# The transposes of P in the second attention: issued by ScalarE in place of SyncE

**Profile.** The page is one execution under the profiler, slowest core; times in us unless marked ns, Lnnn a source line. Parts: engine busy times, 40 slices in busy tenths (PEclk is TensorE's granted clock), DMA queues, the critical chain, the costliest instruction groups (busy, mean ns, idle before and its releaser), DMA issues. The chain is left out here.

```text
span 2492.5 us, 62559 instructions
## 1 busy us (share of the span) xinstructions
PE 2402.2 (96%) x23650; PEld 1648.3 (66%) x23650; DVE 1687.2 (68%) x4815; ACT 1481.4 (59%) x2353; POOL 252.7 (10%) x301
## 2 busy tenths in 40 slices
PE   7788999999999999999999999999999999999998
PEld 3343999999999999999744445454545444444443
DVE  7768999999999999999965233343334444454553
ACT  2348888888888888887533344344444444445442
POOL 0000000000000000000000021111112212332331
PEclk9889999999999999999999999999999999999999
DMA  7955474848383848463154165565776777888886
GB/s 209 286 145 123 132 188 117 209 126 211 124 206 123 200 131 196 135 140 110 31 143 94 56 146 137 130 154 134 160 162 155 172 176 187 198 200 216 207 206 146
DMA packets 753776, 393.75 MB, mean 158 GB/s; under 512 B 485800, under 2 KB 713648, under 8 KB 751536
## 3 DMA queue, kind: packets, MB, share of 16 engines
q1 hardware_dynamic: 749232, 382.91, 62.1%
q10 hardware_dynamic: 4352, 8.39, 1.1%
HBM read 182.46 MB, written 91.29 MB: 110 GB/s over the span
## 5 line engine op out<-in xcount | busy, mean ns | idle before, releaser
L957 PE MATMUL bank<-xs,mask 128*128 128x129 f16 (+1 forms) x16384 | 971.6, 220 | 22.8 <-DVE mask L1061 22.8
L957 PEld LDWEIGHTS bank<-xs,mask 128*128 128x128 bf16 x16384 | 953.0, 97 | 41.7 <-issue 30.0
L993 ACT ACTIVATE sign<-f2b,f 128x512 bf16<-128x512 f32 x1024 | 669.8, 713 | 155.0 <-DVE mask L1061 147.2
L1544 PE MATMUL bank<-v,pT 128*128 128x512 f16 x3072 | 694.0, 381 | 3.2 <-DMA pT<-low_row 3.2
L1061 DVE TENSOR_SCALAR mask<-sign,qm 128x512 bf16<-128x512 bf16 x2048 | 600.0, 346 | 12.1 <-PE bank L957 0.7
L1544 PEld LDWEIGHTS bank<-v,pT 128*128 128x128 f16 x3072 | 301.2, 98 | 340.3 <-issue 6.8
L1517 PE MATMUL bank<-hT 128*128 128x512 f16 (+3 forms) x1728 | 367.1, 362 | 2.7 <-PEq L1156 2.7
L1051 DVE TENSOR_TENSOR sign<-sign,aT 128x1024 bf16<-128x1024 bf16 x512 | 349.6, 683 | 7.3 <-ACT sign L993 7.3
L1642 DVE CUSTOM_DVE_ANT_0 pr<-bank,neg 128x512 f32<-128x512 f32 (+3 forms) x144 | 93.0, 646 | 342.8 <-PE bank L1517 342.5
L1579 ACT ACTIVATE e_row<-bank 128x512 f32<-128x512 f32 (+2 forms) x136 | 75.9, 558 | 407.6 <-DVE cmax L1642 407.5
L1664 DVE TENSOR_TENSOR low_row<-pr,high_row 128x1024 f16<-128x1024 f32 x128 | 162.9, 1273 | 224.2 <-ACT high_row L1600 224.1
(11 more groups left out here) (151 smaller groups left out, 1392.2 us busy)
## 6 DMA issues: line engine op xcount, KB each, us to landing
stage<-in_adj_dram SPq DMA_DIRECT2D x128, 512.0 KB, 4.3
adj_scratch<-row_bf SPq DMA_DIRECT2D x128, 256.0 KB, 2.6
neg<-adj_scratch SPq DMA_DIRECT2D x256, 128.0 KB, 2.6
e_scratch<-e_col SPq DMA_DIRECT2D x112, 256.0 KB, 2.3
x_in<-in_x_dram ACTq DMA_DIRECT2D x16, 512.0 KB, 5.5
y_scratch<-x_in SPq DMA_DIRECT2D x32, 256.0 KB, 4.3
f2b<-f_scratch SPq DMA_DIRECT2D x32, 256.0 KB, 4.4
y<-y_scratch SPq DMA_DIRECT2D x8, 1024.0 KB, 5.7
```

What stands on the lines that cost most here:

```text
L957: op = nc.tensor.matmul(slot(h % 2, i), mask[:, t4, br, it * P:(it + 1) * P], xs[:, h, bass.ds(q * 4 + t4, 1), br, pt, 0:XW].rearrange("p ...
L993: last = nc.scalar.activation(sign[:, q % 2 * 2 + u, j, :], f2b[:, h % 2, :], ACT.Sign, bias=k.f12[:, h, bass.ds(q * 4 + 2 * u + j, 1)])
L1544: last = nc.tensor.matmul(bank[6 + t % 2][:], pT[:, g // 2, a, g % 2 * 4 + j, :], v[:, b, g * 4 + j, :], start=(g == 0 and j == 0 and a == b),
```

**Timings so far.**

| what | before |
|---|---|
| time, median of three (lowest, highest) | 2498.29 us (2497.8, 2501.16) |
| the profiled execution: its time, its span | 2494.48 us, 2492.5 us |
| granted TensorE clock, mean | 0.988 |
| busy over the span | PE 96%, DVE 68%, ACT 59%, POOL 10% |
| second attention | about 1490 us to the end |
| one `exps` half (L1569), one `high` (L1600), one `low` (L1664) | 2092 ns, 1052 ns, 1273 ns |
| a table load of ScalarE ahead of `exps` or of the square root | 1.28 us, two per row tile |
| `e_row` copy (L1579), `e_col` copy (L1589) | 558 ns, 555 ns |
| one group of 12 `values` matmuls in the chain of waits | 2.59 us |
| ACT waiting for a transpose before `high`, whole stage | 145.8 us |

**Reference program.**

```python
node_att = softmax(x @ node_w, axis=0)
h = x @ edge_w
e = where(adj > 0, h @ h.T, NEG_BIG)         # 4096 x 4096, h @ h.T is symmetric
edge_att = softmax(e, axis=1)
y = adj * (node_att * edge_att) @ (x @ weight) + bias
x = layernorm(x + y)
```

**Patch.**

`turn_p` moves from SyncE's program to ScalarE's, with the same waits and the same two DMAs per quarter. In ScalarE's loop the four quarters of row tile t - 1 are issued at slots 2, 4, 6 and 8 of iteration t, while `high` stays at slots 0, 1, 5 and 7. In SyncE's program they stood at slots 1, 3, 5 and 7, behind that slot's mask loads and store, the last one also behind `rows`.

```diff
+TURN_AT = (2, 4, 6, 8)
...
         @block.sync
...
-            def turn_p(t, q):
-
-                sp.wait_ge(s["lo"], t * 4 + q + 1)
-                if t:
-                    sp.wait_ge(s["pv"], (t - 1) * NC + 2 * q + 2)
-                for a, part in enumerate((high_row, low_row)):
-                    sp.dma_start_transpose(pT[:, q, a, :, :], part[:, q % 2, :]).then_inc(pT_in[q], 16)
...
-                    if i % 2 and t:
-                        turn_p(t - 1, i // 2)
                     if i == 6 and t:
                         rows(t - 1)
-            for q in range(3):
-                turn_p(NT - 1, q)
             rows(NT - 1)
-            turn_p(NT - 1, 3)
...
         @block.scalar
...
+            def turn_p(t, q):
+
+                act.wait_ge(s["lo"], t * 4 + q + 1)
+                if t:
+                    act.wait_ge(s["pv"], (t - 1) * NC + 2 * q + 2)
+                for a, part in enumerate((high_row, low_row)):
+                    act.dma_start_transpose(pT[:, q, a, :, :], part[:, q % 2, :]).then_inc(pT_in[q], 16)
...
                     if i in HIGH_AT and t:
                         high(t - 1, HIGH_AT.index(i))
+                    if i in TURN_AT and t:
+                        turn_p(t - 1, TURN_AT.index(i))
```

**Forecast.** The prediction took TensorE to bound the second attention until about 2240 us, then SyncE's queue. It summed 2498 - 6 (late tiles) + 9 (tiles 12 to 23) = 2501 us, 8 times in 10 between 2479 and 2530 us.

**After the run.** Change in run time: +5.1%.

The changed kernel takes 2626.55 us (2623.01 to 2628.16), the kernel before 2498.9 us (2497.8 to 2501.16): 1.0506 times as long, 95% interval 1.0491 to 1.0521, or 128 us more. The profiled execution has a span of 2624.3 us; the kernel runs the same instructions as before (62559; ScalarE is busy 1481.3 us against 1481.4), in more time.

A forecast was written before the change was run, and what follows sets the result against it.

The forecast's parts named there:

- That SyncE would start the load of e sooner: In late row tiles, SyncE issues the load of e without the last transposes ahead of it, 2.7 us sooner.
- ScalarE's cycle would be about 26 us: Late row tiles: 11.5 us work, 10.3 us issues, plus waits; cycle from 26.9 to 26 us, about 6 us gained.
- The term for row tiles 12 to 23: The last turn delays the copy to e_row that TensorE wants: 0.8 us on each of 12 tiles, 9 us.
- The way to slower that was named: Issues meeting the load of e stay 3.75 us on ScalarE's path: 3 us more on last 9 tiles, 2528 us.

**Why the prediction was wrong.**

The prediction was 2501 us, no real change, in a range from 2479 to 2530 us; measured were 2626.55 us. The main cause of the loss: the DMA transposes of the last quarter of P stand in ScalarE's in-order program ahead of the next row tile's exponential, and the second of them is held for 4.1 to 7.1 us there in 18 row tiles, as the load of e is released in the same moment and is in flight. With only that last turn given back to SyncE the kernel took 2503.1 us, 123 of 128 us less; with all eight transposes left on ScalarE, but the last turn put behind the first half of the exponential, it took 2521.95 us, 105 us less.

- **That SyncE would start the load of e sooner** was right. From the end of `low` of quarter 2 to the next load it took 8.7 us before and 5.3 us after. But this was put down as a gain of 0.9 us per late row tile, 6 us in all, and the late cycle went from 26.9 to 34.2 us. The step that failed is that ScalarE's cycle would be about 26 us: the issues were summed at their median of 1.3 us, and the waits behind them were left out. (0.9 us over 8 tiles is 7.2 us, not 6; that changes nothing.) In the late row tile measured, high of the last quarter ends at 2515.39 us and ScalarE's next work, a table load, begins at 2524.46 us, 9.1 us later: 1.2 us for low, 1.25 and 6.48 us for the two issues. Before, the same table load followed high at once, as the issues stood on SyncE.
- **The term for row tiles 12 to 23** was the step most mis-sized. The mechanism was right: behind the last turn stand a table load, the exponential and the copy to `e_row`, and TensorE wants that copy to turn e. It was priced at 0.8 us on each of 12 row tiles, 9 us, with 2.6 us for the two issues. But the load of e is in flight in these tiles too: the second issue alone took 4.15 to 6.12 us there, but for one of 2.80 us. Measured from the load of e of tile 12 to that of tile 24: 438.7 us against 376.8, so 62 us more. Over the whole stage TensorE's weight loads waited 110.0 us for the `e_row` copy, 8.4 us before.
- **VectorE was left out.** Its order has low of quarters 0 and 1 of one row tile ahead of the mask pieces on the next row's loaded e. Low needs the exponential. So a late exponential delays the mask pieces, the row maximum, low of quarter 2 and with it the next turn and load: in late row tiles the first mask piece started 16.7 us after the load was issued, before 8.1 us. The loaded e lay there unused. This closes a loop through ScalarE, VectorE and SyncE, and each row tile from 24 to 31 took 6.7 us longer (237.9 against 190.8 us over seven).
- **The way to slower that was named** was the right one, an issue held while it meets the load of e on ScalarE's path, but it was sized at 3 us on 9 row tiles, 2528 us, and left out of the forecast. The hold came in 19 row tiles, 11 to 29. The trace before had more to say: two issues in a row behind a load of e took 3.75 and 3.42 us, and the second ended at 2386.02 us, 0.3 us after the load had landed (2377.70 plus 8.00). The longest low_row issue before was one of 6.24 us, and it too ended as its load landed (2440.27 and 2440.36 us):

```profile
2382.60 3.42 SPq L1438 DMA_TRANSPOSE pT<-low_row  x1
...
2432.00 8.36 DMA pr<-e_scratch
...
2434.03 6.24 SPq L1438 DMA_TRANSPOSE pT<-low_row  x1
```

So in these cases an issue that began while the load was in flight stood until the load was nearly through, not for the length of one slow issue. When the load was held back until the first half of the exponential had ended, the last turn's second issue took 1.34 to 1.91 us in the same row tiles and the kernel 2552.74 us, 74 us less than the changed one.

- **A slower clock goes with the waits,** and the prediction had no term for it. In the stretch from 2241 to 2432 us before, the granted clock was 0.97; from 2313 to 2550 us after, over the same row tiles, 0.88. Behind a wait for the `e_row` copy, twelve matmuls with V took up to 5.12 us in the chain of waits, against 2.59 us: the lower of the two levels, 1.2 in place of 2.4 GHz. With the last turn back on SyncE the mean clock was 0.985, before 0.988, after 0.97. TensorE's busy time for the same 23650 matmuls rose from 2402.2 to 2441.1 us, and was 2405.4 us with the last turn back on SyncE. The 39 us are an estimate of what the slower clock took, as the ends of matmuls are modelled; how much of it lay on the path was not measured apart.

ScalarE's load as such was not the cause. Between 2000 and 2200 us it was executing or issuing for 156 of the 200 us after the change. With all eight issues still on it and only the last turn moved behind the first half of the exponential it was so for 164 of the 200 us, and the kernel was 105 us faster; with six of the eight still on it 5 us were lost. The Trainium skill, "DMA: Bandwidth & Descriptors", section "Issuing engines are not separate DMA queues", says that DMAs begun by different engines run on the same 16 DMA engines, and that a second issuer only saves the time to initiate, which is usually small beside the DMA. With the first part the traces are in line, as a load begun by SyncE and a transpose begun by ScalarE do get in each other's way; whether it is the DMA engines or something ahead of them that holds the issue, no run here shows. For the second they show an exception: 6.48 us of issue, where the median from issue to landing of the transposes was 4.3 us.

What stays open: how the 128 us divide between place and hold. Holding the load back gives 74 us, but also starts the load later; moving only the last turn to ScalarE cost 76 us with the issue seldom held, but there the turn waited another 1.75 to 5.11 us per row tile for other transposes, and four of its transposes landed only after 14.7 to 17.0 us. The two overlap and don't add up to shares. The rest of 5 us with the last turn back on SyncE, and that of 24 us with it behind the exponential, were not followed.

**What to carry to other kernels.**

Before moving a DMA issue to a compute engine, find what stands right behind it in that engine's program and who waits for that, and price the issue by its longest cases near large transfers, not by its median: a semaphore that releases the issue may release a competing load in the same moment. If the issue must move, put it behind the work that others wait for. And a cycle has to be followed through every in-order engine, since freeing one queue by 3 us is lost if two others stand behind the new place.

**What the runs showed of the hardware.**

- An issue on one queue is held by a load begun on another; with the load kept out of flight the same issue took 1.34 to 1.91 us. In the changed kernel a low_row transpose begun 1.2 to 1.5 us after the load of e stood for 4.11 us (load at 1906.76 us) to 7.06 us (2550.89 us), on the whole longer as the load got wider. One begun 0.91 us after the load (2099.77 us) took 2.80 us. With only the last turn on ScalarE, those begun 0.27 to 0.41 us after a load took 1.52 to 2.33 us. One case there stands out: begun 1.06 us after the load of 2218.66 us, the issue took 11.47 us, and why was not followed.
- A transpose issued just ahead of a load on the other queue can land late though its issue is short: with only the last turn on ScalarE, one begun at 1906.12 us, 0.2 us ahead of a load of e, held its queue for 1.45 us and landed after 14.68 us, and three more like it took 15.15 to 17.00 us; the median there was 3.3 us.
- ScalarE's queue issues a DMA beside an instruction that still runs on the engine, but the next instruction waits for the issue to end: with the last turn behind the exponential, an issue at 2395.06 us overlapped `high` at 2395.14 us, which stands ahead of it in the program, and the copy to `e_col` began at 2400.71 us, 0.1 us after the held issue of 4.16 us.
- The median issue of a transpose costs about the same on either engine: 1.23 us on SyncE, 1.25 us on ScalarE for the high part.
